# Softmax running sums on GpSimd instead of VectorE in an eight-core perceiver layer

### What does this kernel compute?

```python
x = x + xattn(layernorm(x), ctx, ctx)   # 2 x 128 tokens, 2048 context rows, D 512, 16 heads of 32
x = x + attn(layernorm(x))              # softmax(Q) . (softmax(K)^T V), over heads, per token
x = x + ffn(layernorm(x))               # sigmoid(xr @ W_r) * (relu(xk @ W_k)**2 @ W_v), token shift

# xattn, the part that the change touches
logits = einsum('bhqd,bhkd->bhqk', qh, kh) / sqrt(32)
out = einsum('bhqk,bhkd->bhqd', softmax(logits, -1), vh)
```

### What does the change do?

The running sums go from VectorE's queue to GpSimd's. GpSimd makes the first four sums of the first half ahead of its wait for the end of the logits, and the other sums behind the small operations that follow that wait. Each sum raises a new semaphore, `acc_step`, on which VectorE's `low_parts` of the pair now waits, since low parts overwrite the probabilities. GpSimd's own later sums wait for the sum before.

```diff
--- before.py
+++ after.py
@@ -223,7 +223,7 @@
             "in_x in_const in_bv eps_set avg_set ones_set pad_set dve_chain act_chain mix_set bk_set "
             "res_set mean_mm cen_set sq_set var_set var_mm std_set q_mm q_set qp_mm qp_hi_set qp_lo_set c_mm "
             "c_set ct_hi_set ct_lo_set cr_hi_set cr_lo_set qk_mm s_set top_set tr_mm dg_set bc_mm sub_set p_set "
-            "p_hi_set p_lo_set acc_set acc_hi_set acc_lo_set acc_scaled pv_mm pv_last sum_mm u_act u_dve o_mm a_set bv_added y_mm y_mean_mm "
+            "p_hi_set p_lo_set acc_step acc_set acc_hi_set acc_lo_set acc_scaled pv_mm pv_last sum_mm u_act u_dve o_mm a_set bv_added y_mm y_mean_mm "
             "res_half wo_sum wo_mean x1_set cen_split mix_split relu_split proj_q proj_k proj_v km_set spread_mm "
             "ek_sub ek_exp eq_sub eq_exp ksum_mm k_rows q_rows rows_zero k_top r_k_set v_rows_t vt_mm v_copied g_mm g_set "
             "g_last_set share_set h_mean h_added h_mm o_last_set x2_set r_mixed mix_k k_mm r_mm "
@@ -945,18 +945,9 @@
 
             def low_parts(h, pair):
                 dve.wait_ge(S["p_hi_set"], h * PAIRS + pair + 1)
+                dve.wait_ge(S["acc_step"], h * (PAIRS - 1) + max(pair, 1))
                 dve.tensor_tensor(p_lo[:, h, 2 * pair:2 * pair + 2, :], sc[:, h, 2 * pair:2 * pair + 2, :],
                                   p_hi[:, (h * PAIRS + pair) % SLOTS, :, :].bitcast(F32), ALU.subtract).then_inc(S["p_lo_set"], 1)
-
-            def running_sum(h, pair):
-                g = h * PAIRS + pair
-                dve.wait_ge(S["p_set"], g + 1)
-                if pair == 0:
-                    return
-                a = sc[:, h, 0:2, :] if pair == 1 else acc[h][:, :, :]
-                link(dve.tensor_tensor(acc[h][:, :, :], a, sc[:, h, 2 * pair:2 * pair + 2, :], ALU.add))
-                if pair == PAIRS - 1:
-                    dve.tensor_tensor(acc[h][:, 0, :], acc[h][:, 0, :], acc[h][:, 1, :], ALU.add).then_inc(S["acc_set"], 1)
 
             def sum_low(h):
                 dve.wait_ge(S["acc_hi_set"], h + 1)
@@ -1025,53 +1016,38 @@
             less_maximum(0, 3)
             running_maximum(1, 3)
             less_maximum(0, 4)
-            running_sum(0, 0)
-            running_sum(0, 1)
             low_parts(0, 0)
             running_maximum(1, 4)
             less_maximum(0, 5)
             low_parts(0, 1)
             less_maximum(0, 6)
             running_maximum(1, 5)
-            running_sum(0, 2)
             less_maximum(0, 7)
             low_parts(0, 2)
             running_maximum(1, 6)
-            running_sum(0, 3)
             low_parts(0, 3)
             running_maximum(1, 7)
 
-            running_sum(0, 4)
             low_parts(0, 4)
             diagonal(1)
-            running_sum(0, 5)
             low_parts(0, 5)
             shifts(1)
             less_maximum(1, 0)
             less_maximum(1, 1)
-            running_sum(0, 6)
             low_parts(0, 6)
             less_maximum(1, 2)
             less_maximum(1, 3)
-            running_sum(0, 7)
             low_parts(0, 7)
-            running_sum(1, 0)
-            running_sum(1, 1)
             low_parts(1, 0)
             less_maximum(1, 4)
             less_maximum(1, 5)
             low_parts(1, 1)
-            running_sum(1, 2)
             low_parts(1, 2)
             less_maximum(1, 6)
             less_maximum(1, 7)
             sum_low(0)
             for pair in range(3, SLOTS):
-                running_sum(1, pair)
-                if pair == SLOTS - 1:
-                    running_sum(1, SLOTS)
                 low_parts(1, pair)
-            running_sum(1, PAIRS - 1)
             dve.wait_ge(S["pv_mm"], PAIRS)
             dve.tensor_copy(u_sb[:, 0, 2:4, :], ps[:, 6:8, 0:HC]).then_inc(S["u_dve"], 1)
             sum_low(1)
@@ -1297,6 +1273,19 @@
                 pool.tensor_scalar(mix[:, i, :, 0], colt[:, mu, :], 1.0, None, ALU.mult)
                 ins = pool.tensor_scalar(mix[:, i, :, 1], colt[:, mu, :], -1.0, 1.0, ALU.mult, ALU.add)
             ins.then_inc(S["mix_set"], 1)
+            def running_sum(h, pair):
+                n = h * (PAIRS - 1) + pair
+                pool.wait_ge(S["p_set"], h * PAIRS + pair + 1)
+                if pair > 1:
+                    pool.wait_ge(S["acc_step"], n - 1)
+                a = sc[:, h, 0:2, :] if pair == 1 else acc[h][:, :, :]
+                pool.tensor_tensor(acc[h][:, :, :], a, sc[:, h, 2 * pair:2 * pair + 2, :], ALU.add).then_inc(S["acc_step"], 1)
+                if pair == PAIRS - 1:
+                    pool.wait_ge(S["acc_step"], n)
+                    pool.tensor_tensor(acc[h][:, 0, :], acc[h][:, 0, :], acc[h][:, 1, :], ALU.add).then_inc(S["acc_set"], 1)
+
+            for pair in range(1, 5):
+                running_sum(0, pair)
             pool.wait_ge(S["qk_mm"], HALVES * NKT)
             pool.tensor_tensor(res[:, :, :], x_t[:, :, :], over(colt[:, BO, :], TQ), ALU.add).then_inc(S["res_set"], 1)
             pool.memset(a_t[:, :, TQ:TP], 0.0)
@@ -1309,8 +1298,11 @@
                 pool.tensor_tensor(w_sb["w_k"][:, kt, :], w_sb["w_k"][:, kt, :], w_parts["w_k"][:, 0, kt, :],
                                    ALU.subtract).then_inc(rest_set["w_k"], 1)
 
+            for pair in range(5, PAIRS):
+                running_sum(0, pair)
+            for pair in range(1, PAIRS):
+                running_sum(1, pair)
             pool.wait_ge(S["pv_mm"], PAIRS)
-            pool.wait_ge(S["acc_set"], 1)
             pool.memset(k_t[:, :, :, :], 0.0).then_inc(S["rows_zero"], 1)
             pool.memset(q_t[:, :, :], 0.0).then_inc(S["rows_zero"], 1)
```

### What did one profiled run look like?

How to read it: one execution, slowest core, us unless ns; L and a number is a source line. 1 busy time by engine, 2 the same in 40 slices (tenths; PEclk the granted TensorE clock), 3 DMA queues, 4 the chain that set the end, 5 groups by cost and what they waited for, 6 DMA issues and landing times.

```text
span 149.9 us, 3103 instructions; the slowest of 8 cores (148.2 to 149.9 us)
## 1 busy us (share of the span) xinstructions
PE 141.8 (95%) x1276; PEld 138.0 (92%) x1276; DVE 118.0 (79%) x222; ACT 82.0 (55%) x141; POOL 14.7 (10%) x33
## 2 busy tenths in 40 slices
PE   7999999999999999999999999999999889888980
PEld 7889999999999999999999999999999789765980
DVE  0367095988799999794899999999799488769881
ACT  3176447876685687724657762652934604745400
POOL 4200000000000000020000020596000101200000
PEclk9999999999999999999999999999999999999999
DMA  6899999998000000089999100715253000000000
GB/s 87 233 299 339 333 326 343 330 330 317 15 7 0 0 0 4 0 225 298 257 321 313 59 0 4 236 44 173 111 168 111 0 7 0 4 0 0 0 4 18
DMA packets 4189, 19.93 MB, mean 133 GB/s; under 512 B 720, under 2 KB 848, under 8 KB 2256
## 3 DMA queue, kind: packets, MB, share of 16 engines
q1 hardware_dynamic: 4176, 19.74, 42.6%
HBM read 19.68 MB, written 0.07 MB: 132 GB/s over the span
## 4 chain that ended last, share of the span: by engine, by line
PE 82%; DVE 7%; DMA 5%; issue 2%; ACT 2%; SPq 1%; DVEq 0%
PE ps L405 11%; PE ps L409 10%; PE ps L413 10%; PE ps L443 10%; PE ps L449 10%; PE ps L444 10%; DMA wkt_sb<-in_wkt 5%; PE ps L333 4%; PE ps L487 3%; PE ps L381 3%; PE ps L524 2%; PE ps L357 1%; PE ps L345 1%; PE ps L533 1%; ACT v_t L820 1%
## 5 line engine op out<-in xcount | busy, mean ns | idle before, releaser
L443 PE MATMUL ps<-p_hi,cr_hi 128*128 128x264 f32 x120 | 31.0, 289 | 0.0
L444 PE MATMUL ps<-p_hi,cr_lo 128*128 128x264 f32 x120 | 30.4, 284 | 0.0
L444 PEld LDWEIGHTS ps<-p_hi,cr_lo 128*128 128x128 f32 x120 | 22.7, 189 | 0.0
L443 PEld LDWEIGHTS ps<-p_hi,cr_hi 128*128 128x128 f32 x120 | 22.6, 188 | 0.0
L405 PE MATMUL ps<-qp_hi,ct_hi 128*128 128x264 f32 x128 | 21.7, 290 | 0.0
L409 PE MATMUL ps<-qp_hi,ct_lo 128*128 128x264 f32 x128 | 20.9, 285 | 0.0
L413 PE MATMUL ps<-qp_lo,ct_hi 128*128 128x264 f32 x128 | 20.8, 284 | 0.0
L449 PE MATMUL ps<-p_lo,cr_hi 128*128 128x264 f32 x120 | 19.5, 285 | 0.0
L707 ACT ACTIVATE sc<-ps 128x264 f32<-128x264 f32 x32 | 12.4, 390 | 12.2 <-PE ps L413 11.2
L405 PEld LDWEIGHTS ps<-qp_hi,ct_hi 128*128 128x128 f32 x128 | 17.8, 188 | 0.3 <-ACT qp_hi L701 0.2
L409 PEld LDWEIGHTS ps<-qp_hi,ct_lo 128*128 128x128 f32 x128 | 17.7, 188 | 0.0
(11 more groups left out here) (207 smaller groups left out, 239.4 us busy)
## 6 DMA issues: line engine op xcount, KB each, us to landing
cr_raw<-in_ctx_r SPq DMA_DIRECT2D x4, 1024.0 KB, 24.5
ct_raw<-in_ctx_t SPq DMA_DIRECT2D x3, 1024.0 KB, 14.9
wq_sb<-in_wq SPq DMA_DIRECT2D x4, 256.0 KB, 6.6
wkt_sb<-in_wkt SPq DMA_DIRECT2D x2, 512.0 KB, 9.4
w_q_sb<-in_w_q SPq DMA_DIRECT2D x1, 1024.0 KB, 5.9
w_k_sb<-in_w_k SPq DMA_DIRECT2D x1, 1024.0 KB, 9.9
wv_sb<-in_wv SPq DMA_DIRECT2D x1, 1024.0 KB, 13.1
wo_sb<-in_wo SPq DMA_DIRECT2D x1, 1024.0 KB, 16.3
```

Of the source, the lines that this page charges most:

```text
L443: pe.matmul(o, cr_hi[:, t, d], hi, start=t == 0, stop=False)
L444: pe.matmul(o, cr_lo[:, t, d], hi, start=False, stop=False)
```

### How fast was the old version?

| what | us |
|---|---|
| time, median of 3 runs | 153.03 (152.23 to 153.50) |
| the profiled execution, its own time | 151.73 |
| its span on the slowest core | 149.9 |
| PE (TensorE matmul) busy | 141.8 (95%) |
| DVE (VectorE) busy | 118.0 (79%) |
| ACT (ScalarE) busy | 82.0 (55%) |
| POOL (GpSimd) busy | 14.7 (10%) |
| 63 to 90 us (first half's products and on): PE, DVE, POOL busy of 27.0 | 27.0, 23.8, 2.2 |
| 90 to 118 us (second half's products): PE, DVE, POOL busy of 28.0 | 27.9, 26.1, 8.7 |

### What was predicted before the run?

The prediction took TensorE to bound the kernel, with 82% of the chain that ended last. VectorE's second-half lag, less about a microsecond of idle time, gave 153.0 + 1.8 = 154.8 us, range 152.4 to 157.0.

### Did it help?

The kernel now needs 2.2% more time.

| | before | after |
|---|---|---|
| time, median of 4 runs | 152.70 (152.23 to 153.50) | 156.09 (155.35 to 156.77) |
| the profiled execution, its own time | 151.73 | 156.77 |
| its span, slowest core | 149.9 | 155.0 |
| its PE, DVE, ACT, POOL busy | 141.8, 118.0, 82.0, 14.7 | 144.7, 123.3, 81.8, 36.9 |

The ratio is 1.022, 95% interval 1.0176 to 1.0263: about 3.4 us slower. Times here and under Experiments are medians of the runs outside a slower state, in which some cores show a lower granted clock and a run takes over 1.5% more than the fastest: 5 of the 14 runs of before beside the first four experiments, and one run each of two experiments, were in it and are left out. VectorE has 16 instructions fewer and is 5.3 us busier. The two spans differ by more, since the slowest core of after began its logits at 13.6 us, where the other seven began at 11.3 to 12.2.

What follows compares the result with a forecast made beforehand.

Steps and rivals of the forecast that it cites:

- TensorE bounds, so relief of VectorE brings nothing by itself: TensorE computes without a gap from 24 to 112 us, so the 10.7 us taken from VectorE saves nothing.
- a way to the faster side: VectorE's queue, lightened by 10.7 us, runs ahead; weight splits after 90 us come early, tail 1.5 us shorter: 151.3 us.
- A GpSimd sum costs about 1.2 us in series, some 0.5 us more than the sum removed: At each moved sum, a 0.70 us VectorE step becomes a 1.2 us GpSimd step plus handover, about 0.5 us more.
- VectorE pays at the low parts, where it waits for the sum, and GpSimd starves until then: With operands in SBUF, GpSimd starves until VectorE pauses; VectorE now pauses on each low part until the sum is there.
- The first half absorbs it: First half costs nothing: low parts come many microseconds before their matmuls; VectorE waits for the maxima's spread near 71 us anyway.
- VectorE's lag in the second half reaches the residual sum and the last scalings: Seven sums and a halving, 75 to 93 us, put VectorE 2 to 3 us behind; lag beyond about a microsecond reaches the end.

Runs made afterwards that it cites:

- the first four experiments: Against the changed kernel: sums of constants without the wait, 154.85 us; fills for sums, 151.27; first half's sums back on VectorE, 155.13; exponentials a tile later, 155.01.

### Why was the prediction right in direction and half the size?

**Main cause.** An operation of GpSimd and one of VectorE, both with two operands in SBUF, shut each other out. In the changed kernel VectorE's operation beside a GpSimd sum takes 1.71 to 1.85 us in place of 0.70, so VectorE, 16 instructions lighter, is busy 123.3 us instead of 118.0, and the kernel takes 156.09 us in place of 152.70. With the same additions on a constant tile and no wait between the engines the kernel was still slower, 154.85 against 151.86 us (ratio 1.0172, 95% interval 1.0091 to 1.0253), with VectorE's operations again at 1.57 to 1.82 us; with each sum replaced by two fills of about the same length, and the wait kept, it took 151.27 us, 0.5% under before. The wait of the low parts costs little, the reading additions cost the time. The Trainium skill's page "SBUF — State Buffer", section "Who interferes with whom", says that a VectorE instruction with two SBUF inputs contends with a GpSimd instruction that reads SBUF, not with one that only writes it. The trace agrees on both counts: 1.85 us beside an addition, 0.70 us beside a fill.

**TensorE bounds, so relief of VectorE brings nothing by itself: held.** With fills in place of the sums VectorE is relieved of them and nothing contends, and the kernel gained 0.5%. The prediction named a way to the faster side, 151.3 us if VectorE runs ahead and the later weight splits shorten the tail by 1.5 us (153.0 - 1.5 is 151.5). That the run with fills took 151.27 us is luck: the kernel before took 151.86 beside it, so the gain was 0.6 us and not 1.5, some 0.4 us of it from the last pair of products to the next layer.

**A GpSimd sum costs about 1.2 us in series, some 0.5 us more than the sum removed: held for the single sum, high over the kernel.** VectorE's operations beside a sum grew by 1.71 - 0.70 = 1.0 to 1.85 - 0.70 = 1.15 us. Over the whole kernel VectorE is 5.3 us busier for 16 instructions moved, 0.3 us each. The row of GpSimd from which the cost was estimated, 1.15 us for 128x512, is a subtraction of two tiles and not an addition.

**VectorE pays at the low parts, where it waits for the sum, and GpSimd starves until then: wrong.** VectorE showed 0.0 us idle before low parts. The engines took turns operation by operation, and a blocked operation shows as a longer one: low parts too grew, from 705 to 1160 ns in the mean, but the first to grow were the subtractions of the maximum and the running maximum, which wait for no sum.

**The first half absorbs it: the step that failed.** The prediction put the loss in the first half at nothing, because its low parts and the spread of the maxima had microseconds to spare. The path that had none was not looked at: subtraction on VectorE, exponential on ScalarE, the score copies behind it in ScalarE's queue, TensorE's two logits banks. Before, TensorE was never idle there, so the sign of it seemed to cost nothing: ScalarE already waited 1.0 us for those subtractions beside the second half's logits, 0.8 us of it ahead of the last exponential of the first half (the page's 3.5 us for this group are mostly from later).

```profile
60.30 0.65 ACT L713 ACTIVATE sc<-sc 128x528 f32<-128x528 f32 x1 [0.80 <-DVE sc L944]
...
L713 ACT ACTIVATE sc<-sc 128x528 f32<-128x528 f32 x16 | 10.1, 641 | 3.5 <-DVE sc L944 3.5
```

After, that wait is 4.25 us in the same stage and 9.1 us in all, and the logits of the second half take 24.0 us in place of 21.4: 2.6 of the 3.4 us lost, in the stage that the prediction's sum had at nothing. With the exponentials one tile later in ScalarE's queue, and all else as changed, 1.2 of those 2.6 us came back. The other 1.4 us were not taken apart further.

**VectorE's lag in the second half reaches the residual sum and the last scalings: right in mechanism, smaller here.** The prediction's sum had it at 1.8 us. In the change, the two stages behind the logits grew by 0.5 us each; TensorE waited 0.6 us for a scaling on every core, and 0.5 us for the residual sum on four of eight. Alone it was larger: with the first half's sums back on VectorE, TensorE waited 1.8 to 3.2 us for the residual sum and the kernel was 3.3 us slower than before. With the second half's sums back instead, it was 2.3 us slower, all of the loss in the logits. From the turn of the first maxima to the next layer's first projection these two lost 3.4 and 2.25 us, and the change with both lost 3.6, not 5.65. A reading of it, not tested by a run of its own: while the first stall holds TensorE back, VectorE gains on it, and less lag is left to pay. The residual sum comes 45.9 us after the first weighted product before, 48.7 us with the second half's sums alone on GpSimd, and 47.5 us with both.

So the forecast of 154.8 us, +1.8, had the right sign for a cause that was partly the right one, and the place wrong where most of the loss lay. That 156.1 us still fell inside the range of 152.4 to 157.0 was partly luck.

### What carries over to other kernels?

Moving an elementwise operation from VectorE to GpSimd does not run it beside VectorE as long as both read two SBUF operands: count GpSimd's 1.15 us per 128x512 operation as time of both engines, and compare it with the 0.70 us that a 128x528 operation of VectorE saves. When an engine becomes later, follow every queue that waits for it, also those of engines that idle: an in-order queue puts what is urgent (score copies that free a bank) behind what is late (an exponential), and a wait that costs nothing before the change is the path to look at first. And two halves that lose 2.3 and 3.3 us alone may lose 3.4 together: put back one part at a time before a loss is assigned to one place.

### What did the runs show of the hardware?

Who gets its turn is not fixed. GpSimd's product of 256 columns took 3.28 us in the kernel before, where two whole subtractions of VectorE went ahead of it, and again with the first half's sums back on VectorE; with the sums replaced by fills it took 0.62 us. In the changed kernel it took 1.01 us and VectorE's two subtractions 2.76 us in place of 2.35. In these three kernels without fills its record starts 0.16 us behind the start of the same VectorE low part, which takes 0.69 to 0.70 us. The changed kernel's rows:

```profile
101.47 1.01 POOL L1310 TENSOR_TENSOR wo_mean<-wo_sum,avg 128x256 f32<-128x256 f32 x1 [4.67 <-DVE wo_sum L1058]
```

```profile
101.93 2.76 DVE L883 TENSOR_TENSOR w_q_parts<-w_q_sb,w_q_parts 128x1024 bf16<-128x1024 f32 x2
```

The Trainium skill's page "SBUF — State Buffer", section "SBUF: two separate sides", says that whichever of the two starts first gets the pair of ports for the whole instruction. In the kernel before, the product's record starts at 95.38 us, with the low part of 95.22 us still running, and the two subtractions that went ahead of it start from 95.83 us on. So there a later operation passed a waiting one, as far as GpSimd's recorded start can be trusted, and the measurement differs.

A wait of TensorE can cost more than its length. With the first half's sums back on VectorE, core 0's TensorE waited 2.2 us for the residual sum, and its granted clock over the four microseconds that hold the end of the wait was 0.63, so part of them ran at 1.2 instead of 2.4 GHz; its product stage was 3.9 us longer than before. On core 3, which waited 1.8 us, the clock stayed at 1.00 and the stage was 2.0 us longer. The length of the wait alone does not decide it: core 1 waited 2.9 us and stayed at 1.00, core 6 waited 1.8 us and showed 0.57. Stretches of this run (us; busy us and count of PE, PEld, DVE, ACT, POOL; then granted clock, DMA share, GB/s), cores 0, 3, 1 and 6:

```profile
112.00:116.00 4.00, 2.93 (x13) 2.93 (x14) 3.93 (x7) 1.45 (x2) 0.00 (x0) 0.63 0.58 217
...
112.00:116.00 4.00, 2.59 (x21) 2.59 (x22) 3.97 (x6) 1.79 (x2) 0.00 (x0) 1.00 0.73 262
...
112.00:116.00 4.00, 2.82 (x23) 2.82 (x24) 3.93 (x7) 1.56 (x2) 0.00 (x0) 1.00 0.23 94
...
112.00:116.00 4.00, 3.85 (x19) 3.85 (x20) 3.93 (x7) 0.53 (x1) 0.00 (x0) 0.57 0.32 111
```

This is part of the spread of that run's product stage over the cores, 50.9 to 53.8 us.
